# Moving eight of fifteen expert blocks ahead of the second attention, and rebuilding the order of the tail

### Which function is being tuned?

```python
x: (8, 512, 128) float32, four layers, each  x = x + layernorm(f(layernorm(x)))
f1: causal attention, 16 query heads and 4 key heads of 64, rotary
      q, k = rope(x @ Wq), rope(x @ Wk);  y = softmax(mask(q k^T / 8)) v;  y @ Wo
f2: mixture of 8 experts, top 2, plus a shared expert, hidden size 512, gelu (tanh)
      w, idx = top_k(softmax(x @ router_w.T + router_b), 2);  w = w / sum(w)
      shared(x) + sum over e of comb[:, e] * (gelu(x @ w1[e].T + b1[e]) @ w2[e].T + b2[e])
f3: attention without mask, 16 heads of 8, no output projection
f4: router of two layers (128 to 256 to 4), 4 experts, top 2, gelu (erf)
      out += (gelu(xi @ We1[e] + be1[e]) @ We2[e] + be2[e]) * combine_w[e],  xi = x * mask[e]
```

### Which lines change?

The first eight blocks (one expert's own block and the seven overflow ones) run between the maxima of layer c and its main part, together with the shared expert's down product; the other seven, own blocks all, stay in `phase_a`. The overflow weights have six places, the first six are loaded as soon as layer c's stacks are made, and the seventh takes a place that the second block leaves. SyncE's order of puts, fetches and returns of results (`give_back`) is rewritten. For the last sequence all 15 blocks run ahead of the main part of layer c of the sequence before, their results are combined beside that part, and layer d's router and first three experts are interleaved with the last maxima.

```diff
-TURNBANK = (7, 3)
-WSLOT = (8192, 4096, 24576, 20480)
+EARLY = 8
+WSLOT = (8192, 4096, 32768, 28672, 24576, 20480)
+WLANDED = (0, 1, 2, 2, 3, 3)
...
 def block_of(n):
 
-    g, q = n // 4, n % 4
-    return (2 * g + q, None) if q < 2 else (E0 + 2 * g + q - 2, 2 * g + q - 2)
+    return (E0 - 1 + n, n - 1 if n > 0 else None) if n < EARLY else (n - EARLY, None)
+
+
+def turn_bank(i, g):
+
+    return 7 if g == 0 or (g == 2 and i < NSEQ - 1) else 3
+
+
+def last_stage():
+
+    ups = {e: [("up", e, f) for f in range(NF)] for e in range(E1)}
+    downs = {e: [("down", e, t) for t in range(NB)] for e in range(E1)}
+    order = [("max", 0, 0), ("router", 0, 0)] + ups[0] + [("logits", 0, 0)] + ups[1] + [("max", 1, 0), ("max", 2, 0)]
+    order += [("weights", 0, 0), ("max", 3, 0), ("bias", 0, 0)]
+    rest = downs[0] + ups[2] + downs[1] + downs[2]
+    at = 0
+    for v in range(4, 4 * NB):
+        order.append(("max", v, 0))
+        while at < len(rest) * (v - 3) // (4 * NB - 4):
+            order.append(rest[at])
+            at += 1
+    return order
...
             def expert_of(i, j, e):
 
-                if j in (2, 3):
-                    sp.wait_ge(c_pv, 16 * i)
-                if j >= 4:
-                    sp.wait_ge(k_y, BLOCKS * (i - 1) + 4 * (j // 2 - 2) + 3 + j % 2)
-                sp.dma_start(w1x[j % 4][:], io["f0w1"][:, bass.ds(e, 1), :].rearrange("p e f -> p (e f)")).then_inc(s_wx[j % 4], 16)
-                sp.dma_start(w2x[j % 4][:], io["f0w2"][:, bass.ds(e, 1), :, :].rearrange("p e n c -> p (e n) c")).then_inc(s_wx[j % 4], 16)
+                n = j % 6
+                sp.dma_start(w1x[n][:], io["f0w1"][:, bass.ds(e, 1), :].rearrange("p e f -> p (e f)")).then_inc(s_wx[WLANDED[n]], 16)
+                sp.dma_start(w2x[n][:], io["f0w2"][:, bass.ds(e, 1), :, :].rearrange("p e n c -> p (e n) c")).then_inc(s_wx[WLANDED[n]], 16)
 
             def dispatched(i):
 
                 sp.wait_ge(s_chosen, i)
                 experts = [sp.value_load(chosen[0:1, j:j + 1], min_val=0, max_val=E0 - 1) for j in range(EXTRA)]
+                sp.wait_ge(c_stack_ps, len(STACKS) * i)
+                for j in range(6):
+                    expert_of(i, j, experts[j])
                 if i >= 2:
                     sp.wait_ge(f_y["d"], E1 * (i - 2) + 3)
+                sp.wait_ge(s_sent, 128 * i)
+                sp.dma_start(xb[:], sent.rearrange("(n p) c -> p n c", p=P)).then_inc(s_xb, 16)
                 for j in range(EXTRA):
                     sp.dma_start(b1x[:, j, :], io["f0b1"][:, bass.ds(experts[j], 1), :].rearrange("p e f -> p (e f)")).then_inc(s_b1x, 16)
-                sp.wait_ge(c_stack_ps, len(STACKS) * i)
-                for j in range(2):
-                    expert_of(i, j, experts[j])
-                sp.wait_ge(s_sent, 128 * i)
-                sp.dma_start(xb[:], sent.rearrange("(n p) c -> p n c", p=P)).then_inc(s_xb, 16)
-                for j in range(2, 4):
-                    expert_of(i, j, experts[j])
-                return experts
+                sp.wait_ge(k_y, BLOCKS * (i - 1) + 2)
+                expert_of(i, 6, experts[6])
+                for m in range(EARLY // 2):
+                    give_back(i, m)
...
-            def beside_blocks(b, i, experts):
+            def beside_blocks(b, i):
 
                 put(b, 0)
                 fetch(b, 0)
                 put(b, 1)
                 fetch(b, 1)
                 put(b, 2)
-                keys(slice(1, KV0), a_kst)
-                expert_of(i, 4, experts[4])
-                give_back(i, 0)
-                expert_of(i, 5, experts[5])
                 sp.wait_ge(a_scr, 160 * b + 96)
                 put(b, 3)
-                give_back(i, 1)
-                give_back(i, 2)
-                expert_of(i, 6, experts[6])
-                give_back(i, 3)
                 give_back(i, 4)
+                keys(slice(1, KV0), a_kst)
                 sp.wait_ge(a_scr, 160 * b + 128)
                 put(b, 4)
-                for m in range(5, PAIRS):
-                    give_back(i, m)
+                fetch(b, 2)
+                give_back(i, 5)
+                give_back(i, 6)
+                fetch(b, 4)
+                give_back(i, 7)
                 for n in range(4):
                     sp.wait_ge(s_back[n], 32 * i)
-                for p in range(2, 1 + NG):
-                    fetch(b, p)
+                fetch(b, 3)
...
-            experts = dispatched(last)
-            for j in range(2):
-                expert_of(last, j + 4, experts[j + 4])
-                give_back(last, j)
-            rest_of_blocks(last, experts)
+            dispatched(last)
+            for m in range(EARLY // 2, PAIRS):
+                give_back(last, m)
...
-            def blocks_from(i, first, end):
+            def blocks_from(i, first, end, limit):
 
                 for n in range(first, end):
                     block_down(i, n)
-                    if n + 2 < BLOCKS:
-                        if n % 4 == 0 and n + 4 < BLOCKS:
+                    if n + 2 < limit:
+                        if n % 4 == 0 and n + 4 < limit:
                             block_turn(i, n // 4 + 1)
                         block_up(i, n + 2)
+
+            def early_blocks(i, limit):
+
+                block_turn(i, 0)
+                c_turn(i - 1)
+                for t in range(NB):
+                    shared_down(i, t)
+                block_up(i, 0)
+                block_up(i, 1)
+                blocks_from(i, 0, limit, limit)
...
-            def shared_and_router(i, d, a=None):
-
-                shared_down(i, 0)
-                shared_down(i, 1)
-                to_channels_half("d", d, 0)
-                shared_down(i, 2)
-                to_channels_half("d", d, 1)
-                shared_down(i, 3)
-                d_router(d, a)
-
             def phase_a(a, d, i):
 
                 a_second(a, 0)
                 pe.wait_ge(c_att, d + 1)
                 a_pair(a, 1)
                 a_pair(a, 2)
-                pe.wait_ge(a_v, 2 * a + 2)
-                shared_and_router(i, d, a)
+                to_channels("d", d)
+                d_router(d, a)
                 a_pair(a, 3)
                 d_logits_half(d, 0)
                 pe.wait_ge(a_prod, 5 * a + 3)
-                block_turn(i, 0)
+                block_turn(i, 2)
                 d_logits_half(d, 1)
-                block_up(i, 0)
-                block_up(i, 1)
+                block_up(i, EARLY)
+                block_up(i, EARLY + 1)
                 a_pair(a, NG)
-                blocks_from(i, 0, BLOCKS - 2)
+                blocks_from(i, EARLY, BLOCKS - 2, BLOCKS)
                 a_scores(a, 0)
-                blocks_from(i, BLOCKS - 2, BLOCKS)
+                blocks_from(i, BLOCKS - 2, BLOCKS, BLOCKS)
                 a_main(a, "x", i)
...
-                c_main(c, d, following)
-
-            def last_blocks(i, d):
-
-                shared_and_router(i, d)
-                block_turn(i, 0)
-                d_logits(d)
-                block_up(i, 0)
-                block_up(i, 1)
-                blocks_from(i, 0, BLOCKS)
...
-                pieces_of("up", 0)
-                piece("d", d, "weights", 0, 0)
-                pieces_of("up", 1)
-                piece("d", d, "bias", 0, 0)
-                pe.wait_ge(k_ev, PAIRS * c)
-                pieces_of("down", 0)
-                pieces_of("up", 2)
-                pieces_of("down", 1)
-                pieces_of("down", 2)
+                pe.wait_ge(c_exp, 32 * c)
                 to_channels("c", c)
+                c_out(d)
                 c_project(c)
                 c_project_keys(c)
                 c_project_values(c)
                 for u in range(len(STACKS)):
                     c_stacks(c, u)
-                for v in range(4 * NB):
-                    half(c, v)
+                for what, e, m in last_stage():
+                    if what == "max":
+                        half(c, e)
+                    elif what == "router":
+                        to_channels("d", d)
+                        d_router(d)
+                    elif what == "logits":
+                        d_logits(d)
+                    else:
+                        piece("d", d, what, e, m)
...
+            def early_blocks(i, limit):
+
+                block_channels(i, 0)
+                act.wait_ge(c_mt_ps, i)
+                act.activation(mrow[:], ps[:, SBANK, :], ACT.Copy).then_inc(c_mrow, 1)
+                blocks_with(i, 0, limit, limit)
...
+                    if i == NSEQ - 1 and hg == 0:
+                        combine(i)
+                    if i == NSEQ - 1 and hg == 1:
+                        b_out(i)
+                    if i == NSEQ - 1 and hg == 2:
+                        norm_in("c", i)
...
-                block_out(i, 1)
-                block_out(i, 2)
+                block_out(i, 4)
                 a_low(a, 3)
-                block_out(i, 3)
```

(179 more changed lines are left out.)

24 lines of the change are left out of this document (8 added, 16 removed).

### Where does the old version spend its time?

One profiled execution on the slowest core, in us unless ns is written; L12 is line 12 of the kernel. 1 busy time (PEld: TensorE's weight loads), 2 busy tenths in 40 slices (PEclk: granted clock), 3 DMA queues, 4 the chain that ended last, 5 costly groups with the idle time before them and its releaser, 6 DMA issues.

```text
span 2093.7 us, 32648 instructions
## 1 busy us (share of the span) xinstructions
PE 1837.5 (88%) x11819; PEld 1184.6 (57%) x11819; DVE 1250.0 (60%) x3103; ACT 1131.9 (54%) x2393; POOL 435.8 (21%) x778
## 2 busy tenths in 40 slices
PE   4999977979988999879989799888998899889697
PEld 2767642667536774366635666366743766438335
DVE  5862865557735678348675386555773576811643
ACT  2844734666274752667546573656626575266162
POOL 4030030311303112121223113031121311202002
PEclk8999986999899999999999899998989999889689
DMA  6735001370015401063011710146011630102000
GB/s 176 250 102 126 1 14 41 111 190 2 16 45 175 126 6 50 26 209 72 6 55 63 210 31 16 45 132 170 6 32 44 204 78 1 50 26 60 0 1 11
DMA packets 99162, 155.89 MB, mean 74 GB/s; under 512 B 18605, under 2 KB 47034, under 8 KB 98490
## 3 DMA queue, kind: packets, MB, share of 16 engines
q1 hardware_dynamic: 94746, 144.36, 23.9%
q0 software_dynamic: 4256, 9.45, 1.6%
HBM read 98.19 MB, written 55.57 MB: 73 GB/s over the span
## 4 chain that ended last, share of the span: by engine, by line
PE 54%; DVE 18%; ACT 8%; DMA 8%; issue 6%; SPq 3%; POOL 2%; POOLq 0%; DVEq 0%; ACTq 0%
PE ps L975 6%; PE ps L985 6%; DVE nm L1832 6%; PE ps L797 4%; PE ps L806 4%; PE ps L945 4%; ACT pt L1455 3%; PE ps L816 3%; DVE pb L1780 3%; DMA w2x<-f0w 3%; PE ps L905 2%; DVE nm L1771 2%; PE ps L1069 2%; DMA rotated<-lo 2%; DMA yg<-back,places 2%
## 5 line engine op out<-in xcount | busy, mean ns | idle before, releaser
L1415 ACT ACTIVATE pb<-ps,nm 128x128 f32<-128x128 f32 (+3 forms) x512 | 267.9, 530 | 132.4 <-DVE nm L1771 131.9
L1832 DVE TENSOR_REDUCE nm<-ps 128x2 f32<-128x1024 f32 x224 | 259.3, 1219 | 35.5 <-PE ps L905 35.4
L517 POOL TENSOR_SCALAR rstd<-mv 128x2 f32<-128x2 f32 x128 | 28.2, 220 | 1176.3 <-DVE mv L1703 1173.9
L1771 DVE TENSOR_REDUCE nm<-ps 128x1 f32<-128x128 f32 (+3 forms) x512 | 229.7, 484 | 37.0 <-PE ps L783 36.7
L1465 ACT ACTIVATE hid<-ps,f1b 128x512 f32<-128x512 f32 x128 | 86.9, 683 | 255.8 <-PE ps L975 253.0
L1455 ACT ACTIVATE pt<-ps 128x1024 f32<-128x1024 f32 x224 | 210.5, 1023 | 16.7 <-PE ps L933 16.6
L797 PE MATMUL ps<-ident,pb 128*128 128x128 f32 x1280 | 170.5, 281 | 26.6 <-DVE pb L1780 22.0
L782 PE MATMUL ps<-ks,qs 128*128 128x128 f32 (+3 forms) x512 | 185.0, 373 | 0.0
L797 PEld LDWEIGHTS ps<-ident,pb 128*128 128x128 f32 x1280 | 140.9, 143 | 63.2 <-DVE pb L1780 52.2
L783 PE MATMUL ps<-ks,qs 128*128 128x128 f32 (+3 forms) x512 | 168.8, 330 | 0.0
L1780 DVE TENSOR_SCALAR pb<-pb,rsum 128x128 f32<-128x128 f32 (+3 forms) x512 | 164.9, 386 | 4.5
(11 more groups left out here) (256 smaller groups left out, 3576.9 us busy)
## 6 DMA issues: line engine op xcount, KB each, us to landing
qs<-rotated SPq DMA_DIRECT2D x128, 256.0 KB, 5.9
rotated<-hi SPq DMA_DIRECT2D x40, 512.0 KB, 3.8
rotated<-lo SPq DMA_DIRECT2D x40, 512.0 KB, 5.2
w1x<-f0w SPq DMA_DIRECT2D x49, 256.0 KB, 3.7
w2x<-f0w SPq DMA_DIRECT2D x49, 256.0 KB, 4.5
ks<-rotated SPq DMA_DIRECT2D x64, 192.0 KB, 7.4
xb<-sent SPq DMA_DIRECT2D x7, 960.0 KB, 7.5
back<-yb SPq DMA_DIRECT2D x49, 128.0 KB, 4.4
```

Source lines behind the costliest of these rows:

```text
L1415: act.activation(pb[:, h % 2, SEG[i]:SEG[i] + n], ps[:, u % 4, 0:n], ACT.Exp, bias=nm[:, u % 8:u % 8 + 1], accum_out=sums[:, h % 2, i:i + ...
L1771: dve.tensor_reduce(nm[:, u % 8:u % 8 + 1], ps[:, u % 4, 0:P * (u % NB + 1)], AX_X, ALU.max, negate=True).then_inc(a_nm, 1)
L1832: dve.tensor_reduce(nm1[:, i, 2 * gp:2 * gp + 2, hq], ps[:, 2 * gp:2 * gp + 2, :], AX_X, ALU.max, negate=True).then_inc(c_nm, 1)
```

### How fast was the old version?

| what | value |
|---|---|
| time, median of 3 (lowest to highest) | 2091.88 us (2084.21 to 2096.48) |
| profiled execution, its time | 2095.5 us |
| its span | 2093.7 us |
| TensorE matmul busy | 1837.5 us, 88% |
| VectorE busy | 1250.0 us, 60% |
| ScalarE busy | 1131.9 us, 54% |
| chain that ended last | TensorE 54%, VectorE 18%, ScalarE 8%, DMA 8%, issue 6% |
| TensorE waiting for overflow weights | 56.2 us in 6 waits, longest 10.6 us |

### What happened to the run time?

Slower: a run takes 0.63% more time than it did.

The changed kernel took 2104.13 us (median of 20 runs, 2090.15 to 2110.35) beside 2089.61 us for the kernel before in the same runs: a ratio of 1.0063, 95% interval 1.0045 to 1.0082. It is 0.6% slower, about 13 us by that ratio, where 40 us less was forecast.

What follows compares the result with a forecast made beforehand. TensorE was taken as the bound where the change acts, apart from a weight wait of about 10 us a turn. Savings of 15 us in six turns and about 25 us in the tail gave 40 us less, 2053 us; range 2028 to 2083.

Steps and rivals of the forecast that it cites:

- The weight wait: Fourth group of blocks, six turns: TensorE's wait of about 10 us for overflow weights, 56.2 us over the run, goes.
- The blocks cost 19.5 us a turn ahead of layer c's main part and give 22 us back: Eight blocks moved ahead of layer c's main part: 2.5 us saved a turn, 15 us in six turns.
- The tail saves 25 us: Last transposes to end of last maxima and experts: 34 us moved, about 59 us left of 118, about 25 us saved.
- The step that failed: Layer a's attention after its first scores: the forecast sum included no added time there.
- the strongest way to the other side: Layer a: later heads' keys and queries arrive late, 8 us more a turn, about 2100 us; slower overall had chance 0.08.
- the rival: Layer a: late keys and queries of later heads, 8 us a turn, about 2100 us; slower overall had chance 0.08.

### Why was the prediction wrong?

**The main cause.** The change made the kernel slower because layer a's attention began 23.8 us sooner after layer c's main part while the transfers that it needs moved up by much less (in the turn looked at the first query fetch by 1.9 us, the gather of the blocks' results by 7.2 us), so that it ran into them. It took 557.0 us over six turns instead of 496.2. Of these 60.8 us, 34.8 are waits of TensorE and 26.0 the same products at a lower granted clock; they are more than the 22.3 us that the moved blocks won and the 25.8 us of the tail together. With 3 MB a turn of later queries left out (heads 4 to 15 scored with the queries of the first four), the changed kernel fell to 0.9826 of the time before (1.0063 with them), the kernel before only to 0.9933. The dearest single choice that a run shows was an order in SyncE's queue: with nothing changed but the returns of the blocks' results put ahead of the later query fetches, the changed kernel took 0.9900 of the time before, so this one order turned a gain of about 1% into a loss of 0.6%.

**The weight wait goes: right.** 56.2 us of waiting for overflow weights were read off the list of waits, and none is listed after the change.

**The blocks cost 19.5 us a turn ahead of layer c's main part and give 22 us back: right.** The gap between the last shared up product and the main part grew by 20.1 us a turn, and the first scores of layer a came 23.8 us sooner after its start. The reason, that the first scores can't come before the first queries, was right too: 15 blocks had hidden the chain that rotates queries, writes them out and reads them back, and with eight of them gone TensorE waits 2.83 us for the first queries at the place that the chain had set. Most of the removed wait was to become that one; in the turn looked at, 5.4 us more of it came back as smaller waits ahead, for layer d's inputs and a block's activations, which cost nothing further because those queries landed only then.

**The tail saves 25 us: right.** It saved 25.8 us in the two profiles compared, and 21 to 34 us by other pairs of profiles with the old and the new tail; experts and router run between the maxima, and the chain runs through TensorE's products there.

**The step that failed: that layer a's attention costs the same once it has started.** The sum ended at its first scores. It asked when the first queries land and left out all that SyncE still had to move. After the first scores it issued some 7 MB of puts, keys, queries and returns; in the kernel before, only the later queries and two returns, some 3 MB, were left at that point. In the first 25 us of the attention the DMA engines were busy 95% at 265 GB/s, against 57% at 123 GB/s in the kernel before. The prediction did name this as the strongest way to the other side, keys and queries of later heads arriving late, 8 us a turn, 2100 us; it came to 10.1 us a turn and 2104 us, but all ways to a slower kernel together were given 8 chances in 100. Knowing that the first queries already set the start, with the rest of the same queue behind them, was ground for far more.

**And the rival was only half of it.** Typically the transposes of the first head came 9.6 us after the first scores instead of 7.2 us, those of the fifth head about 30 instead of 23.5, and those of the last 84 instead of 74. So 2.4 us were lost at the start, where ScalarE waited 6.17 us for a put to land before it could make the last rotated tile and VectorE stood behind it; some 4 us at the fifth head, which waits for queries; and the rest at the combining, which waits for returned blocks. That last one was not in the prediction. In the turn looked at, the last block's result was copied out 9.3 us after the first scores and its return was issued 10.2 us later, behind a fetch that waited for a put; it landed 7.7 us after that, and only then did GpSimd begin its eight gathers. The loss at the start was read from the trace alone; an order that puts that tile sooner was not run.

**Transfers, not engine order or a clock of its own.** Combining was moved by one head, and the last blocks share the first head with the attention, as they did before the change; a clock that is lower for a reason of its own was the other rival. With the later queries left out the order on the engines stayed as it was, and the attention fell to 510.6 us, with TensorE busy 22.03 us of the first 25 instead of 18.69. The clock did not stay: the granted clock of the attention rose from between 0.91 and 0.95 to between 0.95 and 0.98. So the lower clock is a good part of the price, but it came with the waits. What still separates that from the 474.6 us of the kernel before with the same left out, 6 us a turn, is in part the 2.4 us at the start and a remaining wait for the gather, 2.88 us in the turn looked at, with a granted clock of 0.95 to 0.98 beside 1.00; it was not divided further.

**No order that was run removes both waits.** With the returns ahead of the later queries the wait at the combining went, and the one at the fifth head grew to 5.03 us. Putting the last rotated tile behind the queries of heads 4 to 7 nearly removed the fifth head's wait and left the kernel no faster (1.0100 beside 1.0063), because the returns moved back again and the wait at the combining grew from 4.24 to 10.23 us in the same turn. Both orders together gave 0.9942. Whether an order exists that leaves neither wait stays open.

### What carries over to other kernels?

Work that is moved out of a stretch may have been covering more than the wait that you see there: list everything in the transfer queue that was issued under it, and ask of each item who needs it and when, up to the end of the stage that follows, not only to its first instruction. In a queue served in order, a small return that feeds a long chain (return, gather, combine) belongs ahead of large reads on which less hangs; here that was worth 1.6% of the kernel, although the wait for one of those reads grew from 1.80 to 5.03 us in the turn looked at. When the transfers fill the DMA engines, judge a reordering by both waits, the one it removes and the one it lengthens.

### What did the runs show of the hardware?

A return of 128 KB or less took 3.1 us to land in the median of the changed kernel, and 7.7 to 9.6 us for the three that were issued just behind a 1 MB fetch in the turn looked at. The Trainium skill, in "DMA: Bandwidth & Descriptors", section "Issuing engines are not separate DMA queues", says that transfers initiated by ScalarE, SyncE or GpSimd run on the same 16 DMA engines and interleave. Returns and fetches were both issued by SyncE here: the longer landing at a busy share of 0.95 fits their sharing the engines, and no run here shows it for several issuing engines.

TensorE's wait of 4.24 us cost more than its own length. After it, from 1238.16 us on, the granted clock was 0.50 for 2.4 us, the lower of the two levels, and ten transposes took 2.39 us instead of 1.31. The stretch behind the wait, in the columns of the windows (the last three are the granted clock, the DMA share and GB/s):

```profile
1238.10:1240.50 2.40, 2.34 (x12) 2.29 (x13) 1.58 (x4) 1.38 (x4) 0.00 (x0) 0.50 0.00 0
```

The Trainium skill, in "TensorE: Matmul & The Clock Gate", section "What's actually happening", has the slow clock as the default that activity releases; the row agrees, with about 1.1 us to pay behind this wait.
